# Linear-memory stage of a decoder layer on one core: the residual moves from GpSimd to VectorE, and GpSimd's masks get waits of their own

## The chip, the cores and the metric

One Trainium2 chip, of which the kernel uses one core. The metric is the device time of one execution in microseconds (us), lower is better. Engines: TensorE (PE in the profile; PEld is its weight load), VectorE (DVE), ScalarE (ACT), GpSimd (POOL) and SyncE (SP, which here only issues DMAs). They run side by side and wait for each other through semaphores.

## The reference, cut to what matters

The whole is one decoder layer over x (8 batches x 256 tokens x 256 features): a linear attention, then a gated linear memory with 8 heads of 32, then a mixture of 8 experts, each added to x. The change lies in the second part:

```
max_log_D = jnp.max(log_D, axis=-1, keepdims=True)      # log_D is -inf above the diagonal
D = jnp.exp(log_D - max_log_D)
C = (qk + k_hop) * D
normalizer = jnp.maximum(jnp.abs(jnp.sum(C, axis=-1, keepdims=True)), jnp.exp(-max_log_D))
h = (C / (normalizer + EPS)) @ vh
hn = (h - mu) / jnp.sqrt(var + LN_EPS)
hn = hn * (1.0 + ln_w) + ln_b
...
x = x + hn                                              # the residual
```

Then a layer norm of x, a router and the experts follow.

## The kernel before, in words

The kernel is written by hand: each engine has one program, its order is the order of the code, and waits are written out (`wait_ge` on a semaphore that another instruction has raised). No scheduler moves anything.

The linear-memory stage takes 16 units: unit u is batch b = u // 2 and half of the heads j = u % 2, so an even unit opens a batch and an odd one closes it. For a unit,

- SyncE loads the running maximum, 512 KB, into one of eight tiles `Dm` (`run_max`, L1114);
- GpSimd masks that tile with two affine selects (`mask`, L1165) that read and write it in SBUF;
- ScalarE turns it into decays with eight exponentials (`decay`, L1338 and L1339);
- TensorE makes the scores in PSUM (`score`, L1225 and L1228);
- VectorE adds scores (in PSUM) and hop terms (in SBUF) in two instructions (`add`, "the sums": L1422 and L1425), then multiplies by the decays, both operands in SBUF (`weigh`, L1431);
- TensorE multiplies with the values (`values`, L1243 and L1245).

Once per batch ScalarE copies the result out (`evict`, L1347); VectorE works out the norm in five small instructions after the next batch's even unit (`spread`, L1437 to L1443: three small products on 16 columns, a reduce, one more small one), ScalarE takes the inverse root, and VectorE scales the rows behind the odd unit (`scale`, L1450). GpSimd then takes the residual (`residual`): product with 1 + ln_w (L1172) and addition to X (L1175).

In the code, VectorE's order is add(u), weigh(u), then spread of the batch before if u is even, or scale of it if u is odd. GpSimd's order before is mask 3, mask 4, mask 5, residual 0, mask 6, mask 7, residual 1, mask 8, mask 9, and so on: two masks behind each residual. A mask waits for its load alone. At the end come residual 6 and residual 7. The masks run about two units ahead of the decays that need them.

SyncE's order ties the load of the maxima to VectorE's sums, because the experts' weights are loaded over hop terms that the sums have used up:

```
for u in range(2, NUNIT):
    if u >= NSOON:
        run_max(u)
    if u % 2 == 0 and u // 2 + 1 < B:
        context(u // 2 + 1)
    if u >= 4:
        e = u // 2 - 2
        sp.wait_ge(add_r, 2 * e + 2)
        load_w1(sp, e, u % 2)
```

So from unit 7 on the loads for an odd unit u and for unit u + 1 are issued behind the sums of unit u - 4 (`add_r` counts finished sums), each behind one weight load of 512 KB.

Behind the last unit VectorE takes the row moments, the hidden rows and the router's logits of all batches; spread and scale of the last batch (7) stand in the middle of that, and a barrier of all engines ends the stage.

Of the kernel before, what the change touches and what calls it, by code (L numbers as in the profile page):

```python
# [10 lines left out]
ALU = mybir.AluOpType  # L11
# [3 lines left out]
P = 128  # L15
B, S, D = 8, 256, 256
# [97 lines left out]
def build(nc, x_d, ctx_d, ctxr_d, idx_d, cst_d, wqT_d, wkT_d, wvT_d, woT_d, wk_d, gw_d, sw_d, wg_d, gb_d,  # L114
          rpe_d, lnw_d, lnb_d, rng_d, rnb_d, rw_d, rb_d, lg_d, lb_d, w1_d, b1_d, w2_d, b2_d, out_d):
    ctx = ExitStack()
    with ctx:
# [4 lines left out]
        def sem(name):  # L122
            h = stage[0].enter_context(nc.semaphore(name))
            if stage[0] is early:
                done_with.append(h)
            return h
# [16 lines left out]
        def sb(name, shape, dt=F32):  # L143
            return ctx.enter_context(nc.sbuf_tensor(name, shape, dt))
# [14 lines left out]
        X = sb("X", [P, T, D])  # L159
# [91 lines left out]
        ld_lnb, x_fin, x_ld, x_st = sem("ld_lnb"), sem("x_fin"), sem("x_ld"), sem("x_st")  # L251
# [705 lines left out]
        def products_done(p):  # L957

            return MARKS.index(p) + 1
# [76 lines left out]
        def parts_at(q):  # L1036
# [12 lines left out]
        lnwb = cp(D)  # L1049
# [11 lines left out]
        hn = [co(2, HX, DX) for _ in range(2)]  # L1061
        nrm, var, inv = [[co(2, HX) for _ in range(2)] for _ in range(3)]
        stage[0] = late
        m_ld, w_one, v1_one = sem("m_ld"), sem("m_w_one"), sem("m_v1_one")
        mx_ld, keys_full, mk_r, cent_full, v1_r = sems("m_mx_ld"), sem("m_keys_full"), sem("m_mk_r"), sem("m_cent_full"), sem("m_v1_r")
        nm_ld, far_add, D_r = sems("m_nm_ld", ND), sem("m_far_add"), sem("m_D_r")
        sc_full, add_r, c_r, pv_full = sem("m_s_full"), sem("m_add_r"), sem("m_c_r"), sem("m_pv_full")
        hs_r, sq_r, var_r, inv_r, hn_r, w_r, x2_r = (
            sem("m_hs_r"), sem("m_sq_r"), sem("m_var_r"), sem("m_inv_r"), sem("m_hn_r"), sem("m_w_r"), sem("m_x2_r"))
# [89 lines left out]
        def mlstm_gpsimd(pool):  # L1159
            def mask(u):  # L1160

                pool.wait_ge(nm_ld[u % ND], 16 * (u // ND + 1))
                d = Dm[u % ND]
                for base, step, dst, src in ((1 - P, 1, d[:, :, S:S + P], d[:, :, P:S]), (0, -1, d[:, :, 0:P], d[:, :, 0:P])):
                    ins = nc.gpsimd.affine_select(dst, src, pattern=[[0, XC], [1, P]], compare_op=ALU.is_ge, fill=never,  # L1165
                                                  base=base, channel_multiplier=step)
                ins.then_inc(far_add, 1)

            def residual(b):
                pool.wait_ge(hn_r, b + 1)  # L1170
                h = hn[b % 2].rearrange("p c h d -> p c (h d)")
                nc.gpsimd.tensor_tensor(h, h, lnwb.unsqueeze(1).to_broadcast([P, 2, D]), ALU.mult).then_inc(w_r, 1)  # L1172
                pool.wait_ge(w_r, b + 1)
                xt = X[:, 2 * b:2 * b + 2, :]
                nc.gpsimd.tensor_tensor(xt, xt, h, ALU.add).then_inc(x2_r, 1)  # L1175

            never = pool.to_reg(1.0e30)
            for u in range(2):
                mask(u)
            pool.wait_ge(prod, products_done(NPAIR - 1))  # L1180
            for u in range(2):
                ins = nc.gpsimd.memset(v1[u][:, :, :, DX:NVX], 1.0)
            ins.then_inc(v1_one, 1)
            mask(2)
            pool.wait_ge(x_ld, 16)
            pool.wait_ge(m_ld, 16 * 5)
            nc.gpsimd.tensor_scalar(lnwb, lnwb, 1.0, None, ALU.add).then_inc(w_one, 1)
            pool.wait_ge(w_one, 1)
            for u in range(3, NUNIT):
                mask(u)  # L1190
                if u >= 5 and u % 2 == 1:
                    residual((u - 5) // 2)
            residual(B - 2)
            residual(B - 1)

        def mlstm_tensor(pe, at=None):
            def keys(b):
# [214 lines left out]
        def mlstm_vector(dve):  # L1412
# [32 lines left out]
            def scale(b):  # L1445
                u = b % 2
                dve.wait_ge(inv_r, b + 1)
                if b >= 2:
                    dve.wait_ge(x2_r, b - 1)
                nc.vector.tensor_tensor(hn[u], hs[u][:, :, :, 0:DX], inv[u].unsqueeze(3).to_broadcast([P, 2, HX, DX]),  # L1450
                                        ALU.mult).then_inc(hn_r, 1)

            pads = [0]

# [40 lines left out]
            for u in range(NUNIT):  # L1495
                add(u)
                weigh(u)
                if u % 2 == 0 and u >= 2:
                    spread(u // 2 - 1)
                if u % 2 == 1 and u >= 3:  # L1500
                    scale(u // 2 - 1)
                if u == 6:
                    router_weights()
# [9 lines left out]
            spread(B - 1)  # L1513
            hidden_rows(2)
            scale(B - 1)
            dve.wait_ge(f_rb, 1)
            nc.vector.tensor_tensor(rbb, bank(6, E), rbb, ALU.add).then_inc(f_rs, 1)
# [22 lines left out]
        with nc.Block() as block:  # L1540
# [11 lines left out]
            @block.gpsimd  # L1552
            def _(pool):
                rest = tokens_gpsimd(pool)
                for i, n in enumerate(rest):

                    evenly = NTURNED + 1 + i * (NPAIR - LEAD - NTURNED) // len(rest)
                    if n < NFIRST:
                        pool.wait_ge(x_st, 16 * ((n - NFULL) // 2 + 1))
                        pool.wait_ge(turned, min(evenly, n // 2 - LEAD))  # L1560
                    else:
                        pool.wait_ge(turned, max(last_in(n) // 2 + 1, min(evenly, n // 2 - LEAD)))
                    gather(pool, n)
                mlstm_gpsimd(pool)
# [113 lines left out]
            def _(dve):  # L1678
# [32 lines left out]
                for q in range(NAHEAD, 4 * NGRP + LAG + 1):  # L1711
# [15 lines left out]
                    if q >= 4 + LAG and (q - LAG) % 4 == 0 and g < NGRP:  # L1727
                        if g < NMIX:
                            select(g)
                        elif g % 2 == 1:  # L1730
                            dve.wait_ge(prod, products_done(min((g + 1) * GRP, NBLK + 1) // 2 - 1))
                            nc.vector.tensor_copy(KHx[:, 1, :, g * GRP - P:(g + 1) * GRP - P], single(g)).then_inc(kh_cp[g % 2], 1)
                mlstm_vector(dve)


# [376 lines left out]
```

## Time and profile before

| | us |
|---|---|
| median of 3 runs (lowest to highest) | 859.65 (856.54 to 859.92) |
| profiled execution, its own time | 858.68 |
| its span, first to last instruction | 856.9 |
| units 3 to 15 on VectorE | 435.1 to 506.6 |
| moments, hidden rows and logits on VectorE | 506.6 to 525.3 |
| VectorE busy over the span | 408.9 (48%) |
| GpSimd busy over the span | 427.4 (50%) |

The shares over the whole span say little, since the stages have different limits; the stage in question takes some 90 us of the 857.

### The profile page before, as it was taken

The page shows a single profiled execution, that of the slowest core. Times are in us where ns is not written, and L with a number is a line of the kernel's source. Part 1 is how long each engine was busy: PE and PEld are TensorE (multiplying, and loading weights), DVE is VectorE, ACT ScalarE, POOL GpSimd, SP SyncE. Part 2 cuts the span into 40 slices and gives each one's busy share as a digit, 9 for nine tenths or more (in the row PEclk, how much of TensorE's full clock was granted, in tenths as well). Part 3 has the DMA queues.
Part 4 walks back from the last instruction along what each step waited for, and adds up shares of the span by engine and source line. Part 5 has one row for each costly group of instructions (what it writes and reads, how often), then busy time and mean ns, then how long its engine had stood idle before and what let it go on. Part 6 is the DMA issues. An engine that isn't in the chain of part 4 may idle for free. (4 is left out here: it accounts for less than half of the span.)

```text
span 856.9 us, 17107 instructions
## 1 busy us (share of the span) xinstructions
PE 757.5 (88%) x5866; PEld 668.1 (78%) x5867; DVE 408.9 (48%) x986; ACT 347.4 (41%) x883; POOL 427.4 (50%) x504
## 2 busy tenths in 40 slices
PE   6988888878988889899888885999999999999993
PEld 3666666657988788788777774689999999999992
DVE  2456666545655343332589995723333333333330
ACT  1333333314644243323677743144444444444430
POOL 5466666655566666666436521124444444444441
PEclk8999999989989999989999998999999999999997
DMA  8233333332233334363377799122222222221221
GB/s 283 73 89 110 111 111 109 109 116 77 79 94 89 87 123 137 90 181 111 104 189 219 178 315 330 60 75 37 37 37 37 37 37 37 33 36 34 37 31 19
DMA packets 75285, 87.78 MB, mean 102 GB/s; under 512 B 11936, under 2 KB 65504, under 8 KB 75104
## 3 DMA queue, kind: packets, MB, share of 16 engines
q0 software_dynamic: 19824, 43.93, 20.7%
q1 hardware_dynamic: 51728, 39.59, 15.8%
q10 hardware_dynamic: 3680, 3.54, 1.2%
q8 instruction: 34, 0.56, 0.3%
q14 instruction: 19, 0.16, 0.1%
HBM read 75.57 MB, written 11.47 MB: 102 GB/s over the span
## 5 line engine op out<-in xcount | busy, mean ns | idle before, releaser
L324 POOL DMA_INDIRECT G<-in_rpe,hopi x203 | 196.9, 970 | 120.3 <-issue 44.0
L1935 ACT ACTIVATE G<-ps,U 128x128 f32<-128x128 f32 x312 | 84.7, 382 | 161.4 <-PE ps L1883 161.4
L1883 PEld LDWEIGHTS ps<-G,QT 128*128 128x128 f32 x1248 | 145.2, 192 | 2.0
L1883 PE MATMUL ps<-G,QT 128*128 128x128 f32 x1248 | 145.6, 275 | 0.0
L1892 PE MATMUL ps<-G 128*128 x624 | 141.7, 380 | 1.2 <-DVE G L2079 1.2
L1892 PEld LDWEIGHTS ps<-G 128*128 128x128 f32 x624 | 115.5, 190 | 16.1 <-issue 1.6
L1594 PE MATMUL ps<-U,PET 128*128 128x128 f32 (+3 forms) x768 | 105.1, 277 | 9.4 <-issue 9.0
L1594 PEld LDWEIGHTS ps<-U,PET 128*128 128x128 f32 x768 | 96.3, 195 | 13.5 <-issue 13.2
L967 DVE COPY PET<-ps 128x512 f32<-128x512 f32 x64 | 44.1, 689 | 110.5 <-PE ps L1019 84.8
L1636 ACT ACTIVATE PET<-ps 128x512 f32<-128x512 f32 (+1 forms) x63 | 37.3, 593 | 124.9 <-PE ps L1019 87.1
L1837 POOL DMA_INDIRECT out<-G,slots x39 | 67.1, 1721 | 22.7 <-issue 22.7
L1019 PE MATMUL ps<-cst,G 128*128 128x128 f32 x406 | 66.9, 281 | 6.6 <-issue 6.2
L1817 POOL DMA_INDIRECT G<-hidden_rows,slots x39 | 39.8, 1021 | 57.9 <-DVE U L2031 37.6
L666 ACT ACTIVATE U<-ps 128x512 f32<-128x512 f32 (+2 forms) x56 | 28.5, 511 | 77.1 <-remote 27.6
L1019 PEld LDWEIGHTS ps<-cst,G 128*128 128x128 f32 x406 | 50.6, 151 | 8.1 <-issue 8.1
L798 DVE TENSOR_TENSOR U<-ps,cst 128x1024 f32<-128x1024 f32 x32 | 38.4, 1220 | 33.7 <-remote 14.7
L2049 DVE TENSOR_SCALAR G<-ps,U 128x128 f32<-128x128 f32 x78 | 28.4, 406 | 52.5 <-PE ps L1872 52.5
L1842 POOL TENSOR_TENSOR U<-cst 128x1 f32<-128x1 f32 x39 | 7.3, 188 | 89.5 <-DMA out<-G,slots 89.5
L1920 ACT ACTIVATE QT<-U 128x1024 f32 x39 | 43.1, 1107 | 18.3 <-DVE U L2031 18.3
L1243 PE MATMUL ps<-PET,G 128*128 128x99 f32 x256 | 41.9, 288 | 5.0 <-DVE G L1431 4.1
L2037 DVE TENSOR_SCALAR QT<-U 128x1024 f32 x39 | 27.1, 695 | 35.6 <-issue 35.6
L1594 PE MATMUL ps<-E,PET 128*128 128x128 f32 (+3 forms) x260 | 39.0, 291 | 4.5 <-issue 4.1
(240 smaller groups left out, 1225.2 us busy)
## 6 DMA issues: line engine op xcount, KB each, us to landing
G<-run_max SPq DMA_DIRECT2D x16, 512.0 KB, 7.3
U<-in_w SPq DMA_DIRECT2D x16, 512.0 KB, 6.8
G<-in_w SPq DMA_DIRECT2D x8, 1024.0 KB, 10.1
G<-in_rpe,hopi POOLq DMA_INDIRECT x203
U<-in_ctx SPq DMA_DIRECT2D x8, 256.0 KB
hidden_rows<-QT ACTq DMA_DIRECT2D x8, 256.0 KB, 7.4
out<-X SPq DMA_DIRECT2D x1, 2048.0 KB, 7.5
tokens_kept<-X SPq DMA_DIRECT2D x7, 256.0 KB
```

Source lines behind the costliest of these rows:

```text
L324: pool.indirect_dma_start(out=dst, out_offset=None, in_=rpe_d, in_offset=bass.IndirectOffsetOnAxis(ap=hopi[:, n:n + 1], axis=0)) \
L798: nc.vector.tensor_tensor(am[n % 2], s, tri.unsqueeze(1).unsqueeze(1).to_broadcast([P, 4, 2, P]), ALU.mult).then_inc(am_r, 1)
L967: copy(PET[:, q % NPT, 0:w], bank(turn_bank(q), 512)[:, 0:w]).then_inc(pet_r[q % 2], 1)
L1019: mm = pe.transpose(o[:, n % 2, j, :], src[:, j * P:(j + 1) * P], ident)
L1243: pe.matmul(o, Dm[u % ND][:, hh, c * P:(c + 1) * P], v[0], start=True, stop=(c == 0), skip_group_check=True)
L1594: mm = pe.matmul(o, pet[:, n % 2, j, :], rhs, start=True, stop=True, skip_group_check=True)
L1817: pool.indirect_dma_start(out=z_in[u], out_offset=None, in_=z_dram, in_offset=bass.IndirectOffsetOnAxis(ap=tokg[:, u:u + 1], axis=0)) \
L1837: pool.indirect_dma_start(out=out_d, out_offset=bass.IndirectOffsetOnAxis(ap=tok[:, u:u + 1], axis=0), in_=ysb[u], in_offset=None, bounds_ ...
L1883: mm = pe.matmul(bank(1 + 2 * u + c // 4, 4, P)[:, c % 4], w1c[u][:, k, c], hT[u][:, k, :], start=(k == 0), stop=(k == KC - 1))
L1892: mm = pe.matmul(bank(7, 2, D)[:, u], gel[u][:, c, :], w2s[:, one(e), c, :].rearrange("p o n -> p (o n)"), start=(c == 0), stop=(c == NI - 1))
L1920: nc.scalar.activation(w1c[u][:, 1], w1_of(e, 1), ACT.Copy) \
L1935: ins = nc.scalar.activation(gel[u][:, c, :], bank(1 + 2 * u + c // 4, 4, P)[:, c % 4], ACT.Gelu, bias=b1c[u][:, c:c + 1])
```

## The change: what it does

GpSimd's residual is gone. VectorE does its product and its addition itself, directly behind scale, each waiting for the one before. And each mask from unit 4 on gets a second wait: mask u waits until VectorE has done what stands ahead of the sums of unit u - 3 (for u - 3 = 1 or 2 the weighing of the unit before, `c_r`; for an odd u - 3 the spread ahead of it, `var_r`; for an even u - 3 the residual ahead of it, `x2_r`).

```diff
-            def residual(b):
-                pool.wait_ge(hn_r, b + 1)
-                h = hn[b % 2].rearrange("p c h d -> p c (h d)")
-                nc.gpsimd.tensor_tensor(h, h, lnwb.unsqueeze(1).to_broadcast([P, 2, D]), ALU.mult).then_inc(w_r, 1)
-                pool.wait_ge(w_r, b + 1)
-                xt = X[:, 2 * b:2 * b + 2, :]
-                nc.gpsimd.tensor_tensor(xt, xt, h, ALU.add).then_inc(x2_r, 1)
+            def beside_add(u):
+
+                if 1 <= u < 3:
+                    pool.wait_ge(c_r, u)
+                elif u >= 3 and u % 2:
+                    pool.wait_ge(var_r, (u - 1) // 2)
+                elif u >= 3:
+                    pool.wait_ge(x2_r, u // 2 - 1)
...
             for u in range(3, NUNIT):
+                beside_add(u - 3)
                 mask(u)
-                if u >= 5 and u % 2 == 1:
-                    residual((u - 5) // 2)
-            residual(B - 2)
-            residual(B - 1)
...
                 nc.vector.tensor_tensor(hn[u], hs[u][:, :, :, 0:DX], inv[u].unsqueeze(3).to_broadcast([P, 2, HX, DX]),
                                         ALU.mult).then_inc(hn_r, 1)
+                dve.wait_ge(hn_r, b + 1)
+                if b == 0:
+                    dve.wait_ge(x_ld, 16)
+                    dve.wait_ge(w_one, 1)
+                h = hn[u].rearrange("p c h d -> p c (h d)")
+                nc.vector.tensor_tensor(h, h, lnwb.unsqueeze(1).to_broadcast([P, 2, D]), ALU.mult).then_inc(w_r, 1)
+                dve.wait_ge(w_r, b + 1)
+                xt = X[:, 2 * b:2 * b + 2, :]
+                nc.vector.tensor_tensor(xt, xt, h, ALU.add).then_inc(x2_r, 1)
```

GpSimd before, from the second select of unit 4 on (`m_nm_ld5` is the load into the fifth tile `Dm`, `m_hn_r` the end of scale, `m_w_r` of the product):

```order
L1165 AFFINE_SELECT G<-G 128x4x128
L1165 AFFINE_SELECT G<-G 128x4x128 [waits m_nm_ld5]
L1165 AFFINE_SELECT G<-G 128x4x128
L1172 TENSOR_TENSOR G<-G,PET 128x512 [waits m_hn_r]
L1175 TENSOR_TENSOR X<-X,G 128x512 [waits m_w_r]
L1165 AFFINE_SELECT G<-G 128x4x128 [waits m_nm_ld6]
L1165 AFFINE_SELECT G<-G 128x4x128
L1165 AFFINE_SELECT G<-G 128x4x128 [waits m_nm_ld7]
L1165 AFFINE_SELECT G<-G 128x4x128
```

GpSimd now, the same place (`m_var_r` is the end of a spread, `m_x2_r` of a residual on VectorE):

```order
L1165 AFFINE_SELECT G<-G 128x4x128
L1165 AFFINE_SELECT G<-G 128x4x128 [waits m_nm_ld5,m_c_r]
L1165 AFFINE_SELECT G<-G 128x4x128
L1165 AFFINE_SELECT G<-G 128x4x128 [waits m_nm_ld6,m_var_r]
L1165 AFFINE_SELECT G<-G 128x4x128
L1165 AFFINE_SELECT G<-G 128x4x128 [waits m_nm_ld7,m_x2_r]
L1165 AFFINE_SELECT G<-G 128x4x128
```

The two instructions of the residual have left the queue, and each mask waits for its load and for VectorE.

VectorE before, an odd unit, then the even unit of the next batch:

```order
L1422 TENSOR_TENSOR G<-ps,U 128x4x256 [waits m_c_r,m_s_full]
L1425 TENSOR_TENSOR G<-ps,U 128x4x128
L1431 TENSOR_TENSOR G<-G 128x1536 [waits m_D_r,m_add_r]
L1450 TENSOR_TENSOR G<-G 128x512 [waits m_inv_r]
L1422 TENSOR_TENSOR G<-ps,U 128x4x256 [waits m_c_r,m_s_full]
L1425 TENSOR_TENSOR G<-ps,U 128x4x128
L1431 TENSOR_TENSOR G<-G 128x1536 [waits m_D_r,m_add_r]
L1437 SCALAR_TENSOR_TENSOR G<-G 128x16 [waits m_hs_r]
```

VectorE now, the same place (line numbers are the changed kernel's; L1448 is scale, L1455 the product, L1458 the addition):

```order
L1420 TENSOR_TENSOR G<-ps,U 128x4x256 [waits m_c_r,m_s_full]
L1423 TENSOR_TENSOR G<-ps,U 128x4x128
L1429 TENSOR_TENSOR G<-G 128x1536 [waits m_D_r,m_add_r]
L1448 TENSOR_TENSOR G<-G 128x512 [waits m_inv_r]
L1455 TENSOR_TENSOR G<-G,PET 128x512 [waits m_hn_r]
L1458 TENSOR_TENSOR X<-X,G 128x512 [waits m_w_r]
L1420 TENSOR_TENSOR G<-ps,U 128x4x256 [waits m_c_r,m_s_full]
L1423 TENSOR_TENSOR G<-ps,U 128x4x128
L1429 TENSOR_TENSOR G<-G 128x1536 [waits m_D_r,m_add_r]
L1435 SCALAR_TENSOR_TENSOR G<-G 128x16 [waits m_hs_r]
```

Two instructions, both with two operands in SBUF, stand between scale and the next sums.

## Rows read from the trace of the kernel before

**Rows 1.** Busy times by stretch: PE, PEld, DVE, ACT, POOL, PEclk, DMA; two batches.
```profile
454.67:467.82 13.15, 10.53 (x92) 9.89 (x92) 11.61 (x18) 8.19 (x23) 7.83 (x9) 0.87 0.77 215
...
478.31:489.39 11.08, 8.90 (x92) 8.26 (x92) 10.87 (x13) 8.14 (x23) 6.42 (x7) 1.00 0.74 207
```

**Rows 2.** Waits of VectorE from 433 to 507.
```profile
DVE G L1437 <- ACT G L1347: 3.6, 3, 1.8
```

**Rows 3.** Timeline of VectorE, one batch: start, us, line, operation, names, shapes.
```profile
439.22 1.22 DVE L1422 TENSOR_TENSOR G<-ps,U 128x1024 f32<-128x1024 f32 x1
...
441.07 2.58 DVE L1431 TENSOR_TENSOR G<-G 128x1536 f32<-128x1536 f32 x1
443.57 0.61 DVE L1437 SCALAR_TENSOR_TENSOR G<-G 128x16 f32<-128x16 f32 x1
444.21 0.55 DVE L1438 SCALAR_TENSOR_TENSOR G<-G,EX 128x16 f32<-128x16 f32 x1
444.80 0.54 DVE L1439 SCALAR_TENSOR_TENSOR G<-G 128x16 f32<-128x16 f32 x1
...
446.19 1.22 DVE L1422 TENSOR_TENSOR G<-ps,U 128x1024 f32<-128x1024 f32 x1
...
448.04 1.76 DVE L1431 TENSOR_TENSOR G<-G 128x1536 f32<-128x1536 f32 x1
449.72 0.69 DVE L1450 TENSOR_TENSOR G<-G 128x512 f32<-128x512 f32 x1
450.32 1.22 DVE L1422 TENSOR_TENSOR G<-ps,U 128x1024 f32<-128x1024 f32 x1
```

**Rows 4.** Timeline of GpSimd: masks alone, then residual and masks of that batch.
```profile
432.56 1.22 POOL L1165 TENSOR_SCALAR_AFFINE_SELECT G<-G 128x512 f32<-128x512 f32 x2 [5.65 <-DMA G<-run_max]
...
440.75 1.28 POOL L1175 TENSOR_TENSOR X<-X,G 128x512 f32<-128x512 f32 x1
441.98 3.92 POOL L1165 TENSOR_SCALAR_AFFINE_SELECT G<-G 128x512 f32<-128x512 f32 x4
```

**Rows 5.** Timeline of VectorE: spreads behind ScalarE's copy; the later one without masks.
```profile
467.82 0.38 DVE L1437 SCALAR_TENSOR_TENSOR G<-G 128x16 f32<-128x16 f32 x1 [1.33 <-ACT G L1347]
...
500.96 0.19 DVE L1437 SCALAR_TENSOR_TENSOR G<-G 128x16 f32<-128x16 f32 x1 [0.42 <-ACT G L1347]
501.18 0.19 DVE L1438 SCALAR_TENSOR_TENSOR G<-G,EX 128x16 f32<-128x16 f32 x1
501.40 0.17 DVE L1439 SCALAR_TENSOR_TENSOR G<-G 128x16 f32<-128x16 f32 x1
```

**Rows 6.** Groups on VectorE, 433 to 506.6: count, busy us, mean ns, idle before.
```profile
L1431 DVE TENSOR_TENSOR G<-G 128x1536 f32<-128x1536 f32 x13 | 27.7, 2132 | 0.5
...
L1437 DVE SCALAR_TENSOR_TENSOR G<-G 128x16 f32<-128x16 f32 x7 | 3.5, 506 | 3.6 <-ACT G L1347 3.6
L1438 DVE SCALAR_TENSOR_TENSOR G<-G,EX 128x16 f32<-128x16 f32 x7 | 3.1, 449 | 0.2
L1439 DVE SCALAR_TENSOR_TENSOR G<-G 128x16 f32<-128x16 f32 x7 | 2.7, 383 | 0.2
```

**Rows 7.** Timeline of VectorE: the second sum of unit 9.
```profile
470.97 0.68 DVE L1425 TENSOR_TENSOR G<-ps,U 128x512 f32<-128x512 f32 x1
```

**Rows 8.** Timeline of SyncE: the loads of maxima that follow it.
```profile
472.27 0.66 SPq L1114 DMA_DIRECT2D G<-run_max  x1
...
474.24 1.36 SPq L1114 DMA_DIRECT2D G<-run_max  x1
```

**Rows 9.** DMA issues, us to landing: those at 472.27 and 474.24, all sixteen.
```profile
G<-run_max SPq DMA_DIRECT2D x1, 512.0 KB, 6.8
...
G<-run_max SPq DMA_DIRECT2D x1, 512.0 KB, 8.4
...
DMA to landing us min/median/max: 5.9/7.3/9.6
```

**Rows 10.** Timeline of TensorE behind the last unit: turning hidden rows.
```profile
517.60 1.30 PE L1259 MATMUL ps<-cst,QT 128*128 128x128 f32 x8 [0.62 <-DVE QT L1476]
```

## The prediction

> **What bounds the kernel now.** I read the busy times by stretch first. In a batch of the linear-memory stage VectorE is busy 10.87 of 11.08 us, TensorE 8.90, ScalarE 8.14, GpSimd 6.42, at a granted clock of 1.00, which is 2.4 GHz [rows 1]. The waits say the same: from 433 to 507 VectorE stood still three times, 3.6 us together, always for ScalarE's copy [rows 2]. So in this stage the time is the sum of what stands in VectorE's queue. Its timeline then shows which of these instructions are longer than they need be. One batch lasts 450.32 - 439.22 = 11.10 us; its first weighing takes 2.58 us, its second 1.76, and the three small products of the spread take 0.61, 0.55 and 0.54 [rows 3], where a spread with no mask beside it has 0.19, 0.19 and 0.17 [rows 5]. GpSimd's timeline says why. Its addition to X ran to 440.75 + 1.28 = 442.03, and the weighing, started at 441.07, ended 1.62 later; the four masks started at 441.98, when the weighing was under way, and took 3.92 us, where two alone take 1.22 [rows 4]. The two engines take turns wherever VectorE reads two operands in SBUF. The sums, with one operand in PSUM, are not touched: 1.22 us with the residual beside them as without [rows 3].
>
> **What is removed.** Per batch 2.58 - 1.76 = 0.82 us for the residual's addition and (0.61 + 0.55 + 0.54) - (0.19 + 0.19 + 0.17) = 1.15 for the masks. Over the stage, from the groups: the weighings have 13 x (2.132 - 1.76) = 4.8 us too much; the small products have 7 x ((0.506 - 0.19) + (0.449 - 0.19) + (0.383 - 0.17)) = 5.5 too much [rows 6]. Of the latter about 0.35 belongs to mask 5 at 432.56, which waits for its load before and after and stays [rows 4]. So at most 10.0 us of collisions can go.
>
> **What is added.** VectorE gets the product and the addition. No row shows them there; the nearest is scale, of the same shape with both operands in SBUF, 0.69 us, followed by the next sums 450.32 - 449.72 = 0.60 later [rows 3]. Where an instruction waits for the one before it, the next starts 0.03 to 0.04 behind its end (444.21 + 0.55 to 444.80). So scale, product and addition take 0.72 + 0.72 + 0.60 = 2.04 us in place of 0.60: 1.44 a batch, bounds 1.20 (two more at 0.60) and 1.50. Eight batches: 11.5 us. All of it lies on VectorE's queue, with nothing to hide it: behind it stand the next unit's sums, and for these waits TensorE. That holds for batch 7 too, among the moments and hidden rows: there TensorE waited 0.62 us for VectorE's hidden rows at 517.60 [rows 10], and the rest follows in a chain. GpSimd's queue loses 2.55 us a batch, which is worth nothing by itself. If no mask collided any more, the sum is 11.5 - 10.0 = +1.5 us.
>
> **Where the masks really go.** This decides. The new wait opens a mask at the start of the sums, and 1.22 us of masks would fit into the 1.85 us of the sums (446.19 to 448.04 [rows 3]). But a mask also waits for its load, and the load was hidden before behind the residual. Set t = 0 at the end of an odd unit's sums; for unit 9 that is 470.97 + 0.68 = 471.65 [rows 7]. Behind it SyncE issues a weight load, at 472.27 the maximum of unit 13 and at 474.24 that of unit 14 [rows 8]; they land 6.8 and 8.4 us after issue [rows 9], at t = 7.4 and t = 11.0. The change moves neither issue relative to t = 0. VectorE after the change: weighing to 1.7, scale, product and addition to 3.75, even unit's sums to 5.6, weighing to 7.35, spread. Mask 13 belongs beside the sums from 3.75 to 5.6, and its load comes at 7.4. Even the quickest landing of all sixteen, 5.9 [rows 9], puts it at 6.5, inside the weighing. In either case its two selects fall on the first two small products of the spread: (0.61 - 0.19) + (0.55 - 0.19) = 0.78 us. That holds for masks 7, 9, 11, 13 and 15, all issued at the same place: 3.9 us.
>
> Mask 14 belongs beside the next odd unit's sums. These start at 7.3 + 1.5 for the spread (446.19 - 443.57, less the 1.15 [rows 3]) + 0.78 = 9.6 and end at 11.4; the load lands at 11.0, so the selects reach to about 12.2, into the weighing. Bounds: nothing, if it lands a little earlier, and 0.82, the most that a weighing lost before. Landings differ by some tenths and the second select may find the weighing started already; I take 0.3, nearer the lower bound because 0.4 us of the selects already fit, for masks 6, 8, 10, 12 and 14: 1.5 us.
>
> **ScalarE's copy.** VectorE's two later stalls, 1.33 and 0.42 us [rows 5], came from a copy that was late by so much. With 1.44 more work and 0.82 less ahead of each spread VectorE arrives 0.6 later, so 0.42 goes and 0.6 of 1.33 goes, and a late mask runs inside the rest instead of colliding: together I take -1.5; bounds 0 and -1.75.
>
> **The sum.** 11.5 - 10.0 + 3.9 + 1.5 - 1.5 = +5.4 us on the profiled execution: 858.68 + 5.4 = 864.1. That execution lies 0.97 under the median of the runs, 859.65, and the runs spread over 3.4, so about 0.5% (4.3 us) is what a measurement can tell from no change.
>
> On GpSimd the residual costs VectorE 0.82 us a batch, on VectorE 1.44 [rows 3]. The Trainium skill, page "Perfetto Trace Analysis", section "Optimizing Scalar/DVE Operations", says that work may be taken off a saturated VectorE, but that it shares an SBUF read port with GpSimd, so that moving operations between these two might not help. By that rule, read the other way round, the exchange is even and the sum is near nothing; by the rows it is +0.62 a batch before any mask is counted. The trace agrees that the two get in each other's way (2.58 against 1.76 us), and not that it comes out even.
>
> **Rivals.**
> - The exchange is even and the masks collide with nothing: VectorE paid for GpSimd's work anyway, and now pays for it openly. For it: 10.0 against 11.5. Against it: the landings above. It decides if the odd units' loads land before t = 4.4 (5.6 less 1.22), some 3.8 us after issue instead of 6.8, or if the waiting select does not hold up small products. Time: 858.68 + 1.5 = 860.2, or 858.4 if the stalls vanish too: no change. This is also what the page's rule would give. Chance 0.27.
> - More stalls. With a longer batch and TensorE's work unchanged, TensorE waits more; the stall of 1.33 [rows 5] came in a batch with a granted clock of 0.87, part of it at 1.2 GHz [rows 1]. Two such stalls more and even masks at the full 0.82: 864.1 + 2.6 + 2.6 = 869.3; with one of both, 866.7. Against it: the copy now has 0.6 us of slack. Chance 0.14.
> - Faster: product and addition at 0.60 each, no collision, no stall: 9.6 - 10.0 - 1.75 = -2.1, 856.5, which would still hardly be told from no change. Chance 0.04.
> - That the change does not do what it says is part of my forecast: masks beside the sums in the code, beside the spreads on the chip.
>
> **How the numbers follow.** My forecast, late masks at +5.4, has chance 0.55; its own range goes from +3.6 (even masks free, stalls at -1.75) to +7.6 (even masks at 0.6, half of the 1.5 kept): 862.3 to 866.3. About 0.73 of it lies over 0.5%. Slower: 0.40 + 0.14 = 0.54; faster: 0.03; no change that can be told: 0.43. For 8 in 10 the range reaches down into the even exchange and up to one stall more: 859.3 to 867.5.
>
> **What would show it.** In the profile of the changed kernel: L1429, the weighing of even units, back at 1.76 us; product and addition at about 0.69 each on VectorE, sixteen in all; GpSimd's masks with idle time that ends at the load of run_max, not at VectorE, for all units from 7 on; two of the three small products (L1435 to L1437) still at about 0.6 in each even unit with such a mask; some weighings of odd units at 2.0 or more. The batch would last about 11.7 to 12 us instead of 11.1. Wrong would be: masks whose idle time ends at VectorE's spread or residual and that lie beside the sums; small products at 0.19; a batch of 10.6 us; or a product and an addition that take much less than 0.69.

## The result and the profile after

The changed kernel takes 863.93 us (median of 17 runs, 860.98 to 867.14), the kernel before 858.75 in as many runs (854.44 to 861.63): ratio 1.0064, 95% interval 1.0049 to 1.0080, so slower by 0.6%. The profiled execution took 862.79 us with a span of 860.8, against 858.68 and 856.9.

The waits of both engines say first where the masks went. From 433 to 515 VectorE has none, and from 405 to 515 GpSimd's masks have one kind (total us, times, longest):

```profile
POOL G L1165 <- DMA G<-run_max: 49.9, 12, 7.1
```

All twelve masks from unit 4 on had their load as the last to come. None waited for VectorE. The order of the code says "beside the sums", and the load decides otherwise.

GpSimd's timeline, masks of units 13 and 14 (start, us, what, idle time ahead and its end):

```profile
478.96 1.33 POOL L1165 TENSOR_SCALAR_AFFINE_SELECT G<-G 128x512 f32<-128x512 f32 x2 [6.94 <-DMA G<-run_max]
482.26 1.23 POOL L1165 TENSOR_SCALAR_AFFINE_SELECT G<-G 128x512 f32<-128x512 f32 x2 [1.97 <-DMA G<-run_max]
```

VectorE's timeline beside them, which answers to [rows 3]:

```profile
475.60 1.22 DVE L1420 TENSOR_TENSOR G<-ps,U 128x1024 f32<-128x1024 f32 x1
...
477.44 1.76 DVE L1429 TENSOR_TENSOR G<-G 128x1536 f32<-128x1536 f32 x1
479.12 0.62 DVE L1435 SCALAR_TENSOR_TENSOR G<-G 128x16 f32<-128x16 f32 x1
479.77 0.55 DVE L1436 SCALAR_TENSOR_TENSOR G<-G,EX 128x16 f32<-128x16 f32 x1
480.36 0.17 DVE L1437 SCALAR_TENSOR_TENSOR G<-G 128x16 f32<-128x16 f32 x1
...
481.38 1.22 DVE L1420 TENSOR_TENSOR G<-ps,U 128x1024 f32<-128x1024 f32 x1
...
483.23 1.86 DVE L1429 TENSOR_TENSOR G<-G 128x1536 f32<-128x1536 f32 x1
485.01 0.68 DVE L1448 TENSOR_TENSOR G<-G 128x512 f32<-128x512 f32 x1
485.73 0.69 DVE L1455 TENSOR_TENSOR G<-G,PET 128x512 f32<-128x512 f32 x1
486.45 0.69 DVE L1458 TENSOR_TENSOR X<-X,G 128x512 f32<-128x512 f32 x1
487.06 1.22 DVE L1420 TENSOR_TENSOR G<-ps,U 128x1024 f32<-128x1024 f32 x1
```

The reader sees the first weighing back at 1.76 us, two of the three small products still at 0.62 and 0.55, the third free, and scale, product and addition in 487.06 - 485.01 = 2.05 us. The batch lasts 487.06 - 475.60 = 11.46 us.

The groups on VectorE from 433 to 512, for [rows 6] (count, busy us, mean ns, idle before):

```profile
L1429 DVE TENSOR_TENSOR G<-G 128x1536 f32<-128x1536 f32 x13 | 23.1, 1776 | 0.5
...
L1448 DVE TENSOR_TENSOR G<-G 128x512 f32<-128x512 f32 x7 | 5.2, 745 | 0.0
L1455 DVE TENSOR_TENSOR G<-G,PET 128x512 f32<-128x512 f32 x7 | 5.2, 737 | 0.2
L1458 DVE TENSOR_TENSOR X<-X,G 128x512 f32<-128x512 f32 x7 | 4.8, 691 | 0.2
...
L1435 DVE SCALAR_TENSOR_TENSOR G<-G 128x16 f32<-128x16 f32 x6 | 3.3, 544 | 0.0
L1436 DVE SCALAR_TENSOR_TENSOR G<-G,EX 128x16 f32<-128x16 f32 x7 | 3.1, 450 | 0.2
...
L1437 DVE SCALAR_TENSOR_TENSOR G<-G 128x16 f32<-128x16 f32 x7 | 1.2, 175 | 0.2
```

The weighings lost 4.6 us, near the 4.8 hoped for (27.7 to 23.1 busy), the third small product is free, the other two are as long as they were.

The tail, on TensorE, for [rows 10]:

```profile
521.42 1.30 PE L1257 MATMUL ps<-cst,QT 128*128 128x128 f32 x8 [0.62 <-DVE QT L1483]
```

The same wait of 0.62 us, later: what batch 7's residual adds on VectorE passes through.

### The profile page after: what moved, and what is told of

Read it like the earlier page. It is cut to its first block and busy times, and to the rows that moved or that the text cites. A ratio compares the mean times of both kernels' runs of the same rounds, so it can differ in the third digit from the quotient of the medians.

```text
span 860.8 us, 17120 instructions
## 1 busy us (share of the span) xinstructions
PE 753.8 (88%) x5866; PEld 665.1 (77%) x5867; DVE 418.0 (49%) x1002; ACT 348.7 (41%) x883; POOL 407.0 (47%) x488
## 5 line engine op out<-in xcount | busy, mean ns | idle before, releaser
L324 POOL DMA_INDIRECT G<-in_rpe,hopi x203 | 199.8, 984 | 115.1 <-issue 46.3
L1601 PE MATMUL ps<-U,PET 128*128 128x128 f32 (+3 forms) x768 | 107.0, 279 | 13.6 <-issue 13.5
L1019 PE MATMUL ps<-cst,G 128*128 128x128 f32 x406 | 63.9, 278 | 4.5 <-issue 3.8
L1165 POOL TENSOR_SCALAR_AFFINE_SELECT G<-G 128x512 f32<-128x512 f32 x32 | 24.9, 803 | 50.0 <-DMA G<-run_max 49.9
```

Of the source, the lines that this page charges most:

```text
L324: pool.indirect_dma_start(out=dst, out_offset=None, in_=rpe_d, in_offset=bass.IndirectOffsetOnAxis(ap=hopi[:, n:n + 1], axis=0)) \
L1019: mm = pe.transpose(o[:, n % 2, j, :], src[:, j * P:(j + 1) * P], ident)
L1601: mm = pe.matmul(o, pet[:, n % 2, j, :], rhs, start=True, stop=True, skip_group_check=True)
```

## The experiments

Ratios are to the kernel before, timed on the same chip, with the 95% interval behind them.

**The masks' second wait taken out.**

```diff
             for u in range(3, NUNIT):
-                beside_add(u - 3)
                 mask(u)
```

> The changed kernel without the masks' second wait: the residual is on VectorE, the masks wait for their loads alone. Theory (late loads): in the changed kernel the idle time ahead of every mask from unit 4 on ended at the load, so the second wait holds nothing and this is the changed kernel again: ratio to before 1.006 (1.004 to 1.008), some 864 us, with two small products of about 0.6 us in five spreads. Rival (the second wait is what costs): without it the masks run sooner, the collisions shrink and the time falls by 2 us or more below the changed kernel's, ratio 1.003 or less.

Measured: ratio 1.0080 (1.0054 to 1.0106), which holds the changed kernel's 1.0064. GpSimd's waits in this run, from 425 to 515:

```profile
POOL G L1165 <- DMA G<-run_max: 50.4, 11, 7.6
```

With the wait or without it, the load ends the idle time. Four of the five spreads have two small products of 0.52 to 0.62 us, the fifth has one, behind a stall. The second wait alone does nothing that these intervals can tell, neither good nor harm.

**The loads two units earlier.** The load of unit u + 2 is issued where that of unit u stood:

```diff
-                if u >= NSOON:
-                    run_max(u)
                 if u % 2 == 0 and u // 2 + 1 < B:
                     context(u // 2 + 1)
+                if NSOON <= u + 2 < NUNIT:
+                    run_max(u + 2)
```

> The changed kernel with each load of the maxima from unit 4 on issued two units earlier, so that the masks' second wait is the last to end and they lie beside the sums. Theory (late loads): the collisions go, five times 0.78 us on the small products, 0.75 at unit 6 and 0.24 on two weighings, 4.9 us together: some 859 us, ratio to before 1.000 (0.998 to 1.002), all small products at 0.19 us, the masks idle until VectorE's spread or residual. Rival (the residual on VectorE is the whole cost, the collisions hide in slack): 863 us or more, ratio 1.005 and up. Second rival (the masks get in the way of the sums too): the sums grow beyond 1.22 and 0.68 us.

Measured: ratio 1.0010 (0.9988 to 1.0031): level with the kernel before, 5.5 us under the run without waits (853.78 against 859.32, same chip). GpSimd's waits from 425 to 515 now end at VectorE, five at the residual's addition and five at the spread's last product:

```profile
POOL G L1165 <- DVE X L1458: 23.3, 5, 5.9
POOL G L1165 <- DVE G L1441: 22.7, 5, 6.9
```

The timeline of GpSimd, a mask that starts 0.15 us behind the start of the sums, then VectorE beside it (the mask lies beside the second pair of sums, at 472.29):

```profile
472.44 1.22 POOL L1165 TENSOR_SCALAR_AFFINE_SELECT G<-G 128x512 f32<-128x512 f32 x2 [3.76 <-DVE G L1441]
```

```profile
467.31 1.22 DVE L1420 TENSOR_TENSOR G<-ps,U 128x1024 f32<-128x1024 f32 x1
...
472.29 1.22 DVE L1420 TENSOR_TENSOR G<-ps,U 128x1024 f32<-128x1024 f32 x1
473.43 0.68 DVE L1423 TENSOR_TENSOR G<-ps,U 128x512 f32<-128x512 f32 x1
474.14 1.76 DVE L1429 TENSOR_TENSOR G<-G 128x1536 f32<-128x1536 f32 x1
...
477.87 1.22 DVE L1420 TENSOR_TENSOR G<-ps,U 128x1024 f32<-128x1024 f32 x1
```

The selects end at 473.66, before the weighing; sums and weighing have their shortest times; the batch lasts 477.87 - 467.31 = 10.56 us instead of 11.46. The late loads were the change's loss. Once they are early, what it gains pays for the residual on VectorE and no more, as far as the interval can tell.

**The kernel before with the same earlier loads.** Edit as above.

> The kernel before with the same earlier loads and nothing else. Theory: its masks from unit 6 on stood behind the residual and never waited for a load, so this is the kernel before again: ratio 1.000 (0.9985 to 1.0015), 2.58 us weighings and 0.6 us small products unchanged. Rival (earlier loads are worth something by themselves, or cost something by crowding the context loads at the stage's start): 0.3% or more away from before, and then the kernel with both edits owes that part to the loads.

Measured: ratio 1.0010 (0.9987 to 1.0033). Its weighings on VectorE, 424.6 to 497.9:

```profile
L1431 DVE TENSOR_TENSOR G<-G 128x1536 f32<-128x1536 f32 x13 | 27.7, 2130 | 0.5
```

As [rows 6], to 2 ns. Earlier loads are worth nothing that can be told where something else is waited for.

**Earlier loads without the second wait,** the fourth corner: both edits above on the changed kernel.

> The changed kernel with earlier loads and without the masks' second wait, the fourth corner of loads and waits. Theory: a load that is issued one pair of units earlier lands at the same place in VectorE's cycle, 7 us behind an odd unit's sums, so a mask that starts when it lands meets the same two small products: about 0.78 us in each of five batches again, ratio to before 1.005 (1.003 to 1.008), as the changed kernel. Then neither the waits nor the earlier loads do anything alone, and only both together take the collisions away. Rival (earlier loads are enough, since the tiles' free times spread the masks out): ratio 1.001 as with both.

Measured: ratio 1.0072 (1.0050 to 1.0094). Ratio and conclusion as expected, but not the place. Groups on VectorE from 428.5 to 505.8:

```profile
L1428 DVE TENSOR_TENSOR G<-G 128x1536 f32<-128x1536 f32 x13 | 23.3, 1795 | 0.5
...
L1447 DVE TENSOR_TENSOR G<-G 128x512 f32<-128x512 f32 x7 | 6.1, 869 | 0.0
L1454 DVE TENSOR_TENSOR G<-G,PET 128x512 f32<-128x512 f32 x7 | 5.5, 781 | 0.2
```

Four spreads, not five, had two small products of about 0.6 us; masks that start as their loads land met scale and product too (0.869 and 0.781 us, against 0.683 and 0.692 in the run with both edits). Of the four corners three lie at 1.006 to 1.008 and one at 1.001: waits and loads work only together.

**The price of one instruction on VectorE.** The kernel with earlier loads, without the residual's product, so 1 + ln_w is left out:

```diff
-                nc.vector.tensor_tensor(h, h, lnwb.unsqueeze(1).to_broadcast([P, 2, D]), ALU.mult).then_inc(w_r, 1)
-                dve.wait_ge(w_r, b + 1)
```

> The changed kernel with earlier loads, and without the residual's product (1 + ln_w is left out of the computation; scale and addition stay). It measures what one instruction of 0.69 us on VectorE's queue costs. Theory (VectorE's queue is the time of this stage): 0.72 us a batch, eight batches, 5.8 us less than the kernel with earlier loads: 853 us, ratio to before 0.993 to 0.994, ScalarE's copy just in time. Rival (other engines follow close behind, so that a shorter queue only waits): less than 3 us below it, ratio 0.997 and up, with new idle time on VectorE ahead of the spreads.

Measured: ratio 0.9943 (0.9921 to 0.9964), 848.42 us: 5.4 under the kernel with earlier loads, where 5.8 were expected. A batch, with TensorE, ScalarE and GpSimd behind VectorE (busy times by stretch):

```profile
462.15:472.07 9.92, 8.89 (x94) 8.26 (x94) 9.60 (x14) 8.04 (x23) 2.45 (x4) 1.00 0.67 166
```

10.56 - 9.92 = 0.64 us a batch for an instruction of 0.69. The queue is the time. What is missing to 0.69 lies for the most part ahead of the reduce: it starts at 466.41, 0.11 behind the last small product instead of 0.04, and ScalarE's square, for which it waits, ends only at 466.31.

**The residual split.** Earlier loads; product on VectorE, addition on GpSimd beside the even unit's sums, masks of two units beside the odd unit's:

```diff
-                dve.wait_ge(w_r, b + 1)
-                xt = X[:, 2 * b:2 * b + 2, :]
-                nc.vector.tensor_tensor(xt, xt, h, ALU.add).then_inc(x2_r, 1)
...
             for u in range(3, NUNIT):
-                beside_add(u - 3)
+                if u >= 6 and u % 2 == 0:
+                    pool.wait_ge(var_r, u // 2 - 2)
                 mask(u)
+                if u >= 7 and u % 2 == 1:
+                    residual((u - 7) // 2)
```

> The changed kernel with earlier loads, the residual split: the product stays on VectorE, the addition goes back to GpSimd and runs beside the even unit's sums (one operand in PSUM), and the masks of two units (four selects, 2.44 us) run beside the odd unit's sums (1.85 us). Theory (VectorE's queue is the time, and what GpSimd does beside the sums is free): the queue is that of the run without the product, 0.72 us a batch less than with both, and the last select holds up the odd unit's weighing by some 0.5: against before -5.8 + 6 x 0.5 = -2.8 us, ratio 0.9965 (0.994 to 0.999). Rival (GpSimd is now too slow: 2.44 + 1.28 us and its waits): masks late for ScalarE's decays, no gain, ratio 1.000 or more.

Measured: ratio 0.9978 (0.9956 to 1.0000). The gain is a little less than expected, and its interval just reaches no change. The last select held up not the weighing but the scale behind it, 433.7 to 503.1:

```profile
L1449 DVE TENSOR_TENSOR G<-G 128x512 f32<-128x512 f32 x7 | 6.5, 932 | 0.0
```

(0.932 - 0.683) x 7 = 1.7 us; GpSimd's four selects took 3.94 us, the last waiting for the weighing:

```profile
478.31 3.94 POOL L1165 TENSOR_SCALAR_AFFINE_SELECT G<-G 128x512 f32<-128x512 f32 x4 [3.69 <-DVE G L1442]
```

**The split, with the first select beside the reduce.** Of an even unit's two selects the first now waits for the last small product, the second, as before, for the end of the spread:

```diff
+                if fine:
+                    pool.wait_ge(m_ch, 4 * (u // 2) - 8)
...
+                    if fine and base:
+                        pool.wait_ge(var_r, u // 2 - 2)
```

> As the split, with the first of the four selects released one step earlier, behind the spread's third small product, so that it runs beside the reduce (0.69 us, one operand), and the other three beside the odd unit's sums. Theory: nothing collides any more in the steady batch, 9.9 us a batch instead of 11.1, ratio to before 0.9935 to 0.995, some 0.3% under the plain split. Rival (the select still runs when the spread's last small product comes, or ScalarE's copy becomes the limit): no better than the plain split.

Measured: ratio 0.9971 (0.9947 to 0.9995). The steady batch is 9.94 us and nothing collides in it, as expected; the time is not. Two batches, at a granted clock of 0.93 and at 1.00:

```profile
462.37:473.79 11.42, 10.50 (x102) 9.89 (x101) 9.68 (x14) 8.90 (x24) 3.73 (x5) 0.93 0.67 199
473.79:483.72 9.93, 8.90 (x94) 8.26 (x94) 9.60 (x14) 8.05 (x23) 3.73 (x5) 1.00 0.63 167
```

VectorE waited 1.41 us for ScalarE's copy in the first and 2.7 once near the stage's start, where the kernel before waited 1.33 [rows 5] and 1.8 [rows 2]. So the stalls did not shrink with the queue: 4.1 us in place of 3.6. The plain split's profiled execution had a granted clock of 1.00 throughout and no stall beside the one of 1.8, so the two traces can't be set side by side there. That the two come out level is within their intervals.

**All of the residual on GpSimd, masks as in the last:** the kernel before, with earlier loads and these waits.

> The kernel before with earlier loads and the finely placed masks, and the whole residual left on GpSimd: its product beside the even unit's sums, its addition into that unit's weighing as before. Theory: 1.15 us a batch of mask collisions go, the 0.82 of the addition stays, VectorE gets nothing new: -5 us, ratio 0.994 (0.992 to 0.997), weighings of even units still 2.58, small products 0.19. Rival (ScalarE's copy, which was just in time, stops VectorE ahead of the spread instead): half of it or less, ratio 0.997 or more, with idle time ahead of the spreads.

Measured: ratio 0.9965 (0.9935 to 0.9995). Groups on VectorE, 436 to 504.9:

```profile
L1435 DVE TENSOR_TENSOR G<-G 128x1536 f32<-128x1536 f32 x13 | 27.7, 2132 | 0.4
...
L1441 DVE SCALAR_TENSOR_TENSOR G<-G 128x16 f32<-128x16 f32 x7 | 1.2, 176 | 4.1 <-ACT G L1351 4.1
```

Weighings as long as before, small products free, 4.1 us of stalls where there were 3.6 [rows 2]. It gained some 3 us where 5 were expected. Of the missing 2, the trace shows 0.5 in these stalls and 1.2 in the router's weight products, which came under selects (last section). Both of the last two beat the kernel before and the changed one by their intervals; between them nothing is decided.

## Why the prediction came out, point by point

The stretch from the sums of unit 3 to the first row moments lasted 506.63 - 435.10 = 71.5 us before and 509.00 - 434.38 = 74.6 after: +3.1. To the end of the last logits it is 90.2 and 94.7: +4.5. The stage started 0.7 earlier by the span's clock, so the profiled span shows +3.9.

| step | predicted | the trace after |
|---|---|---|
| residual on VectorE, a batch | 1.44 | 2.05 - 0.60 = 1.45 |
| of it in the tail, batch 7 | 1.44 | 4.5 - 3.1 = 1.4 |
| collisions with masks and residual that go | -10.0 | -10.0: weighings at 1.76, small products at 0.19 where no mask lands |
| odd units' masks on two small products | 5 x 0.78 | 5 x (0.43 + 0.36) = 3.9 |
| even units' masks and unit 6 | 5 x 0.3 = 1.5 | 0.75 + 0.14 + 0.10 = 1.0 |
| stalls for ScalarE's copy | -1.5 | -1.75 |
| sum | +5.4 | +4.7 by these rows; +4.5 in the trace, +5.2 by the medians |

**What bounds the stage**, the lock-step of the two engines and the late loads held. The loads were issued relative to the sums as before and landed 6.5 us later for unit 13 (issued at 472.31, [rows 9] 6.8), at the end of the weighing. Of the four corners of loads and waits only early loads with the waits took these collisions out.

**Missed in size:** the step "for masks 6, 8, 10, 12 and 14: 0.3 each". Unit 6 cost 0.75: its load came as the weighing began, its two selects waited behind it and then held up scale (1.12 us) and product (1.00), which I had not counted as exposed. Timeline of GpSimd, then of VectorE in unit 3:

```profile
436.25 3.27 POOL L1165 TENSOR_SCALAR_AFFINE_SELECT G<-G 128x512 f32<-128x512 f32 x2 [1.82 <-DMA G<-run_max]
```

```profile
436.22 1.76 DVE L1429 TENSOR_TENSOR G<-G 128x1536 f32<-128x1536 f32 x1
437.90 1.12 DVE L1448 TENSOR_TENSOR G<-G 128x512 f32<-128x512 f32 x1
439.05 1.00 DVE L1455 TENSOR_TENSOR G<-G,PET 128x512 f32<-128x512 f32 x1
```

Units 8 and 10 cost nothing, 12 and 14 0.14 and 0.10: their selects began early enough in the sums to be nearly done. With that the batch came out at 11.4 to 11.5 us and not at the 11.7 to 12 that I named as a sign, but for the one with the router's weights in it (12.0), and no weighing of an odd unit reached 2.0.

**The stalls.** In the profiled execution of the changed kernel the granted clock was 1.00 from 433 to 515 and VectorE never waited. Two runs in which the clock fell show what the later arrival alone is worth, the one without the second wait (0.89 in the batch ahead) and the one with earlier loads (0.88):

```profile
463.62 0.60 DVE L1434 SCALAR_TENSOR_TENSOR G<-G 128x16 f32<-128x16 f32 x1 [0.69 <-ACT G L1344]
```

```profile
460.18 0.19 DVE L1435 SCALAR_TENSOR_TENSOR G<-G 128x16 f32<-128x16 f32 x1 [0.66 <-ACT G L1345]
```

Of the 1.33 us some 0.65 went, near the 0.6 of the prediction. That the rest went too in the changed kernel's trace goes with its clock of 1.00, which the prediction had not foreseen; that the clock is the reason is argued, not shown.

**Luck.** The median of 863.93 lies 0.2 us from the forecast 864.1, nearer than the working had earned: the rows above add up to +4.7, the two profiled executions differ by 862.79 - 858.68 = 4.1, and the even units' masks cost less than forecast and elsewhere.

**The rivals.** The even exchange happens, but only with earlier loads and the second wait together (1.001): 10.0 us of collisions go against 11.5 of work. The Trainium skill, page "Perfetto Trace Analysis", section "Optimizing Scalar/DVE Operations", warned that moving operations between these two engines might not help, and that run agrees. In the changed kernel as written the exchange was not even (1.0064). More stalls did not come.

## What to carry to other kernels

A wait that places work beside other work is worth what the latest of its other conditions allows: before moving an instruction, work out when its load lands, counted from the work that it is to lie beside. Where one engine's queue is the time, an instruction that comes to it costs its length, and a collision that goes pays only the blocked part; add both up before exchanging. And test a placement with its load made early: here neither, waits alone, loads alone and both together gave 1.008, 1.006, 1.007 and 1.001.

## What the runs showed that was not expected

An instruction with a single tensor operand can be held up too. The mask that waits for the spread ahead of unit 7's sums does not meet those sums first: the router's weight products (L1495 and L1496) stand between. They take 0.28 and 0.22 us undisturbed, and two of the four came under its selects (449.00 to 450.22) in the run with earlier loads:

```profile
449.04 0.62 DVE L1496 TENSOR_SCALAR U<-PET 128x8 f32<-128x8 f32 x1
449.57 0.73 DVE L1495 TENSOR_SCALAR GT<-cst,PET 128x128 f32<-128x128 f32 x1
```

In the split, its finer version and the run with the residual on GpSimd, three of the four came under selects (0.61 to 0.73 us), 1.2 us together, which their expectations had left out. The reduces (0.69, under a select in the last two of these) and the sums (1.22 and 0.68) under selects were never longer. So "one operand in SBUF" is not the line between them. The Trainium skill, page "SBUF — State Buffer", section "Who interferes with whom", counts tensor_scalar among the operations that can take the shared pair of ports, and says that a reduce on trn2 never contends. These rows agree with both.
